# Layer 1's mixture of a vision tower: tokens sorted by expert group instead of every expert over every token

### What is the reference?

```python
def _gate(x, w_gate):                      # x: [T,H]
    scores = sigmoid(x @ w_gate.T)         # E = 16, G = 4, TOPK_G = 2, TOPK = 4
    sv = scores.reshape(T, G, E // G)
    group_scores = top_k(sv, 2)[0].sum(-1)
    top_groups = top_k(group_scores, TOPK_G)[1]
    allowed = zeros((T, G), bool).at[arange(T)[:, None], top_groups].set(True)
    masked = where(allowed[:, :, None], sv, -inf).reshape(T, E)
    _, idx = top_k(masked, TOPK)
    w = take_along_axis(scores, idx, axis=1)
    return w / (w.sum(-1, keepdims=True) + 1e-06), idx

weights, idx = _gate(x, w_gate)
combine = (one_hot(idx, E) * weights[..., None]).sum(1)
g = silu(einsum('th,efh->tef', x, w1_e))
u = einsum('th,efh->tef', x, w3_e)
routed = einsum('tef,ehf,te->th', g * u, w2_e, combine)
shared = silu(x @ w1_s.T) * (x @ w3_s.T) @ w2_s.T
h = layernorm(h + routed + shared)
```

### What was edited?

Block 3 is rewritten after layer 0's pattern. The norm of layer 1's attention leaves its result in xc instead of hP. Each token is scattered twice, once for each of its two groups, as a row of its 256 features and its 16 combine weights, into an internal tensor (grouped) sorted by group. There are 22 blocks of 128 rows (NB3). Each block reads its group number into a register, loads the group's four experts in one transfer of the size of one layer-0 expert, runs them side by side, and sums their four outputs by the rows' weights (one on ScalarE, three on VectorE). The two shared experts are computed over the ten token tiles on TensorE after the router's logits. The results are gathered, added, normalized as rows, and turned back to hP. The tensor grouped is cleared at the kernel's start, beside rows. Hunks left out renumber semaphore counts in later blocks, remove helpers that no longer have a use, and lay out the buffers.

```diff
-                    if layer == 0:
+                    if layer in (0, 2):
                         ins = v.tensor_tensor(xc[:, k, sl], xc[:, k, sl], rs[:, sl], ALU.mult)
                     else:
...
             clear = aT[:, :, :, :].rearrange("q k a t -> q (k a t)")[:, 0:8 * D]
-            cleared = inp["rows"].rearrange("(q y) d -> q (y d)", q=P)
+            cleared = {name: inp[name].rearrange("(q y) d -> q (y d)", q=P) for name in ("rows", "grouped")}
             nc.sync.dma_start(wA[:, tw.at:w0.at], inp["attn0"]).then_inc(attn0_loaded, 16)
             nc.sync.wait_ge(pads_zeroed, 4)
-            for at in range(0, NBLK * D, 8 * D):
-                n = min(8 * D, NBLK * D - at)
-                nc.sync.dma_start(cleared[:, at:at + n], clear[:, 0:n]).then_inc(rows_cleared, 16)
+            for name, at, n in CLEARED:
+                nc.sync.dma_start(cleared[name][:, at:at + n], clear[:, 0:n]).then_inc(rows_cleared, 16)
...
             v = nc.vector
             v.wait_ge(y_gathered[h], gathered)
+            lo, m = tiles[0][0], len(tiles)
             for k in range(2):
-                for i, n in tiles:
-                    ins = v.scalar_tensor_tensor(out=X[:, i, :], in0=at[k][:, i, :], scalar=weights[:, k, i:i + 1],
-                                                 in1=X[:, i, :], op0=ALU.mult, op1=ALU.add)
+                if weights is None:
+                    ins = v.tensor_tensor(X[:, lo:lo + m, :], X[:, lo:lo + m, :], at[k][:, lo:lo + m, :], ALU.add)
+                else:
+                    for i, n in tiles:
+                        ins = v.scalar_tensor_tensor(out=X[:, i, :], in0=at[k][:, i, :], scalar=weights[:, k, i:i + 1],
+                                                     in1=X[:, i, :], op0=ALU.mult, op1=ALU.add)
                 dve_then(ins)
...
+        G3, O3 = 4, 4
+        W3 = D + G3 * O3
+        NB3 = (2 * NT + G3 * (P - 1)) // P
+        NBA = NBLK + NB3
...
         def block3_sync():
-            ffn_sync(3, lambda sp: combine_sync(1, 16))
+            sp = nc.sync
+            sp.wait_ge(h_ready, NG * 4)
+            sp.dma_start(shared_w, inp["ffn1_shared"]).then_inc(sh_loaded, 16)
+            sp.wait_ge(router_dve, ROUTE3["groups"])
+
+            def weights(b):
+                n = NBLK + b
+                sp.wait_ge(ex_down, n - 3)
+                e = sp.value_load(eg3_i[0:1, b:b + 1], min_val=0, max_val=G3 - 1)
+                src = inp["ffn1"][bass.ds(e, 1)].rearrange("a q n -> q (a n)")
+                sp.dma_start(w1s[n % 4], src).then_inc(ex_full[n % 4], 16)
+
+            for b in range(4):
+                weights(b)
+            sp.wait_ge(rows_scattered, 2 * 16 * 2 * NTL)
+            for x, (lo, hi) in enumerate(XG3):
+                src = inp["grouped"][lo * P:hi * P, :].rearrange("(b q) d -> q b d", q=P)
+                sp.dma_start(xb3[:, lo:hi], src).then_inc(xg_loaded[x], 16)
+            for b in range(NB3):
+                if b + 4 < NB3:
+                    weights(b + 4)
+                sp.wait_ge(ex_out, NBLK + b + 1)
+                sp.dma_start(inp["yrows"][b * P:(b + 1) * P, :], ye3[:, b % 2, :]).then_inc(ye_stored[b % 2], 16)
 
         def block3_pe():
             pe = nc.tensor
             block_before(pe, 3)
-            logits_pe(g1_w, 16, 7)
-            pe.wait_ge(gate_exp, 1)
-
-            def turn_combine():
-                combine_pe(1, 16)
-                pe.wait_ge(combT_copied, 1)
-
-            ffn_pe(3, first_steps_done=turn_combine)
-            ln_pe(3)
...
+            def shared_up(i, n):
+                if i >= 2:
+                    pe.wait_ge(sh_hid, i - 1)
+                for part in range(2):
+                    for u in range(2):
+                        for k in range(KD):
+                            at = u * UNIT + (2 * part + k) * P
+                            mm = pe.matmul(PS[:, 2 * (i % 2) + part, u * P:u * P + n], shared_w[:, at:at + P],
+                                           xc[:, k, i * P:i * P + n], start=(k == 0), stop=(k == 1))
+                mm.then_inc(sh_up, 1)
+
+            def shared_down(i, n):
+                pe.wait_ge(sh_hid, i + 1)
+                if i >= 2:
+                    pe.wait_ge(sh_out, i - 1)
+                for u in range(2):
+                    at = u * UNIT + 4 * P
+                    mm = pe.matmul(PS[0:n, SHARED_BANK[i % 2], 0:D], h3[:, i % 2, u * P:u * P + n],
+                                   shared_w[:, at:at + D], start=(u == 0), stop=(u == 1))
+                mm.then_inc(sh_down, 1)
+
+            pe.wait_ge(sh_loaded, 16)
+            pe.wait_ge(router_act, ROUTE3["sigmoid"])
+            for i, n in TILES:
+                shared_up(i, n)
+                if i:
+                    shared_down(*TILES[i - 1])
...
+            def turn_x(b):
+
+                for x, (lo, hi) in enumerate(XG3):
+                    if b == lo:
+                        pe.wait_ge(xg_loaded[x], 32)
+                pe.wait_ge(ex_x_ready, NBLK + b - 1)
+                for k in range(KD):
+                    mm = pe.transpose(PS[:, 6 + b % 2, k * P:(k + 1) * P], xb3[:, b, k * P:(k + 1) * P], ident)
+                mm.then_inc(xe_ready, 1)
+
+            def up(b, part):
+                n = NBLK + b
+                if part == 0:
+                    pe.wait_ge(ex_full[n % 4], 16 * (n // 4 + 1))
+                    pe.wait_ge(ex_x_ready, n + 1)
+                    pe.wait_ge(ex_hid, n - 1)
+                for u in range(O3):
+                    for k in range(KD):
+                        at = u * UNIT + (2 * part + k) * P
+                        mm = pe.matmul(PS[:, 2 * (b % 2) + part, u * P:(u + 1) * P], w1s[n % 4][:, at:at + P],
+                                       xt3[:, b % 2, k, :], start=(k == 0), stop=(k == 1))
+                if part:
+                    mm.then_inc(ex_up, 1)
+
+            def down(b):
+                n = NBLK + b
+                pe.wait_ge(ex_hid, n + 1)
+                pe.wait_ge(ex_out, n)
+                for u in range(O3):
+                    at = u * UNIT + 4 * P
+                    mm = pe.matmul(PS[:, 4 + u // 2, u % 2 * D:(u % 2 + 1) * D], h3[:, b % 2, u * P:(u + 1) * P],
+                                   w1s[n % 4][:, at:at + D], start=True, stop=True)
+                mm.then_inc(ex_down, 1)
+
+            turn_x(0)
+            for b in range(NB3):
+                up(b, 0)
+                if b + 1 < NB3:
+                    turn_x(b + 1)
+                up(b, 1)
+                if b:
+                    down(b - 1)
+            down(NB3 - 1)
...
         def block3_act():
             a = nc.scalar
             block_before(a, 3)
-            a.wait_ge(gate_ready, 1)
-            a.activation(g_e, PS[:, 7, 0:256], ACT.Sigmoid).then_inc(gate_exp, 1)
-            ffn_act(3)
-            ln_act(3)
+            a.wait_ge(router_pe, ROUTE3["logits"])
+            a.activation(sc3.rearrange("q i e -> q (i e)"), PS[:, 7, 0:NTL * 16], ACT.Sigmoid).then_inc(router_act, 1)
+            for i, n in TILES:
+                a.wait_ge(r_x_ready, NTL + i + 1)
+                a.activation(x3[0:n, i, :], PS[0:n, i % 7, 0:D], ACT.Copy).then_inc(r_x_evac, 1)
+            for i, n in TILES:
+                a.wait_ge(sh_up, i + 1)
+                if i >= 2:
+                    a.wait_ge(sh_hid, i - 1)
+                a.activation(sg3[:, i % 2, 0:2 * P].rearrange("q (u n) -> q u n", u=2)[:, :, 0:n],
+                             PS[:, 2 * (i % 2), 0:2 * P].rearrange("q (u n) -> q u n", u=2)[:, :, 0:n],
+                             ACT.Silu).then_inc(sh_sg, 1)
+
+            def silu(b):
+                a.wait_ge(ex_up, NBLK + b + 1)
+                a.wait_ge(ex_hid, NBLK + b - 1)
+                a.activation(sg3[:, b % 2, :], PS[:, 2 * (b % 2), :], ACT.Silu).then_inc(ex_sg_ready, 1)
+
+            def first(b):
+                a.wait_ge(ex_down, NBLK + b + 1)
+                a.wait_ge(ye_stored[b % 2], 16 * ((NBLK + b) // 2))
+                a.activation(ye3[:, b % 2, :], PS[:, 4, 0:D], ACT.Identity, bias=zcol[:, 0:1],
+                             scale=ws3[:, b, 0:1]).then_inc(ex_first, 1)
+
...
+        def block3_pool():
+            po = nc.gpsimd
+            po.wait_ge(router_dve, ROUTE3["indices"])
+            po.wait_ge(r_x_evac, 2 * NTL)
+            for i, n in TILES:
+                for k in range(2):
+                    po.indirect_dma_start(inp["grouped"], bass.IndirectOffsetOnAxis(ap=at3[0:n, k, i:i + 1], axis=0),
+                                          X3[0:n, i, :], None, bounds_check=NB3 * P - 1,
+                                          oob_is_err=False).then_inc(rows_scattered, 16)
+            for y in range(2):
...
         def block3_dve():
             v = nc.vector
             block_before(v, 3)
-            ffn_begin_dve()
-            ffn_dve(3, gate3_dve())
-            ln_dve(3)
...
+            slot = slot3.rearrange("q e i -> q i e")
+            for k in range(2):
```

(145 more changed lines are left out.)

265 lines of the change are left out of this document (117 added, 148 removed).

### What does the profiler show before the change?

How to read it: one execution, slowest core, us unless ns; L and a number is a source line. 1 busy time by engine, 2 the same in 40 slices (tenths; PEclk the granted TensorE clock), 3 DMA queues, 4 the chain that set the end, 5 groups by cost and what they waited for, 6 DMA issues and landing times.

```text
span 1700.1 us, 27806 instructions
## 1 busy us (share of the span) xinstructions
PE 1332.5 (78%) x11170; PEld 1006.0 (59%) x11170; DVE 831.7 (49%) x1444; ACT 436.2 (26%) x785; POOL 304.3 (18%) x638
## 2 busy tenths in 40 slices
PE   7996499909889999897787878589889986119980
PEld 6775499907667777565565656457667765114440
DVE  2774122243366666325454546442488876811113
ACT  0433011115311111544233422321333324001211
POOL 2001300040000000315455554310000000041004
PEclk9996699959799999888777879889999997559995
DMA  6001788620022223100000000010200002329961
GB/s 243 2 3 72 256 305 311 237 79 1 0 73 71 94 71 100 56 1 1 1 2 1 2 1 2 1 53 0 84 2 3 2 8 83 162 67 364 420 266 46
DMA packets 40074, 150.69 MB, mean 89 GB/s; under 512 B 5415, under 2 KB 18240, under 8 KB 31514
## 3 DMA queue, kind: packets, MB, share of 16 engines
q1 hardware_dynamic: 36250, 142.76, 22.7%
q0 software_dynamic: 3712, 6.34, 1.2%
HBM read 137.40 MB, written 15.05 MB: 90 GB/s over the span
## 4 chain that ended last, share of the span: by engine, by line
PE 62%; DVE 15%; issue 8%; POOL 7%; ACT 4%; DMA 3%; SPq 1%; POOLq 0%; DVEq 0%; ACTq 0%
PE PS L894 11%; PE PS L1190 6%; PE PS L877 6%; PE PS L1202 3%; PE PS L2639 3%; DVE arena L686 2%; PE PS L1889 2%; PE PS L215 2%; PE PS L306 2%; PE PS L1862 1%; PE PS L504 1%; PE PS L1963 1%; PE PS L484 1%; PE PS L1944 1%; PE PS L1933 1%
## 5 line engine op out<-in xcount | busy, mean ns | idle before, releaser
L894 PE MATMUL PS<-hP,ring 128*128 128x296 f32 x768 | 211.3, 418 | 9.2 <-DVE hP L242 5.6
L894 PEld LDWEIGHTS PS<-hP,ring 128*128 128x128 f32 x768 | 146.7, 191 | 58.2 <-DVE hP L242 6.1
L877 PE MATMUL PS<-arena,ring 128*128 128x296 f32 x384 | 111.6, 413 | 2.6 <-DVE arena L945 2.6
L920 ACT ACTIVATE arena<-PS 128x296 f32<-128x296 f32 x96 | 40.0, 417 | 251.0 <-PE PS L894 251.0
L945 DVE TENSOR_TENSOR arena<-arena,PS 128x296 f32<-128x296 f32 x96 | 44.2, 462 | 106.0 <-ACT arena L920 105.8
L877 PEld LDWEIGHTS PS<-arena,ring 128*128 128x128 f32 x384 | 72.0, 188 | 27.4 <-DVE arena L945 2.5
L1889 PE MATMUL PS<-acc,arena 121*64 121x127 f32 x512 | 53.3, 393 | 42.8 <-issue 39.3
L2761 POOL DMA_INDIRECT rows<-arena x20 | 19.4, 971 | 363.0 <-DVE arena L2894 357.2
L1889 PEld LDWEIGHTS PS<-acc,arena 121*64 121x64 f32 x512 | 47.9, 208 | 45.9 <-issue 45.9
L2355 POOL TENSOR_SCALAR ring<-ring 128x2304 f32<-128x2304 int32 x2 | 12.1, 6039 | 255.4 <-DVE hP L242 255.4
L528 PE MATMUL PS<-arena 128*37 128x296 f32 x384 | 56.9, 419 | 0.0
(11 more groups left out here) (441 smaller groups left out, 2879.6 us busy)
## 6 DMA issues: line engine op xcount, KB each, us to landing
ring<-in_ffn SPq DMA_DIRECT2D x14, 1536.0 KB, 8.1
arena<-scratch SPq DMA_DIRECT2D x16, 592.0 KB, 5.1
wA<-in_ffn SPq DMA_DIRECT2D x6, 1536.0 KB, 7.6
spare<-in_ffn SPq DMA_DIRECT2D x6, 1536.0 KB, 8.6
ring<-in_experts SPq DMA_DIRECT2D x8, 1024.0 KB, 8.9
wA<-in_experts SPq DMA_DIRECT2D x8, 1024.0 KB, 12.3
hP<-in_experts SPq DMA_DIRECT2D x16, 512.0 KB, 14.2
ring<-in_ffn SPq DMA_DIRECT2D x18, 384.0 KB, 3.0
```

Source lines behind the costliest of these rows:

```text
L877: mm = pe.matmul(PS[:, 4 + 2 * (g % 2) + c, 0:GN], ring[:, s, at:at + P], hact[:, x % 2, :], start=(u == 0), stop=(u == U - 1))
L894: mm = pe.matmul(PS[:, 2 * (x % 2) + b, 0:GN], ring[:, s, at:at + P], hgroup(k, g), start=(k == 0), stop=(k == KD - 1))
```

### How long did it take before?

| | |
|---|---|
| time, median of 3 runs | 1699.62 us (1698.85 to 1702.29) |
| the profiled execution: its own time, its span | 1701.87 us, 1700.1 us |
| mean granted TensorE clock | 0.876 |
| busy: TensorE (PE), VectorE (DVE), ScalarE (ACT), GpSimd (POOL) | 78%, 49%, 26%, 18% |
| HBM read, written | 137.40 MB, 15.05 MB |

### What happened to the run time?

New time over old: 0.9835, so faster.

The kernel takes 1673.37 us (median of 4 runs, 1671.72 to 1674.91), against 1700.95 us for the kernel before beside it: ratio 0.9835, 95% interval 0.9814 to 0.9857, that is 27.6 us less. The profiled execution has a span of 1670.3 us and took 1672.45 us itself.

The account below looks back on a forecast made before the run. TensorE was taken to bound layer 1's mixture: 26 + 30 + 125 + 43 = 224 us against 258.8, 35 us less, some 5 us given back, making 1670 us, range 1655 to 1690.

Parts of the forecast that it names:

- TensorE sets the pace of a block: Layer 1's new expert loop: same matmuls and weights as a layer-0 block, so the same cost, 5.66 us each.
- Copying layer 0's stretches: Layer 1's whole new stage: priced from layer 0's scattered mixture, already timed in the trace before; 224 us against 258.8.
- Routing: From the norm's end to the first scatter: sigmoid, group choice and top four in small VectorE steps, 26 us.
- scatter and load: From first scatter to the first block's input: 20 scatters, then the load, 30.1 us, shared experts beside it.
- gather to hP: From last block's output to hP: gather, norm and turn, 44.3 us in layer 0, about 1 us less here, 43.
- The loop: From the first block's input to the last block's output: 22 blocks of 5.66 us, 124.6 us.
- the three weighted sums fit under TensorE: VectorE in each new block: its three weighted sums fit under the block's TensorE time, adding nothing.
- The reserve of 5 us: Some 5 us given back from the 35 us saving, for the shared experts and a slower granted clock.
- a tail of the shared experts: Beside scatter and load: shared experts need some 28 us, so at most some 5 us shows.
- a slower clock after the gather: Behind the idle gather: a slower granted clock, sharing the some 5 us given back.
- The way to a slower kernel: Single down buffer and sums stretch blocks to 7.3 us, 36 us more, shared experts 10: 1715 us; slower, chance 0.07.

### Why was the prediction right, and which term of it was off?

**The main cause.** Layer 1's mixture was 72 TensorE steps of 3.0 us (one expert over 296 tokens), 216 us, and is now 22 TensorE blocks of 5.52 us (four experts over 128 sorted rows), 121.4 us: 94.6 us less. Of these, 24 us are the shared experts' eight steps, which now run beside the scatter; the other 70.6 us are routed experts, each token meeting eight of them instead of 16. Most of the gain is paid back in stretches where TensorE has little or nothing to do. Ahead of the loop the new kernel spends 26.4 us on routing and 30.2 us on scatter and load, 56.6 us, where the old one had 27.3 us outside its steps and its norm: 15.7 us of router ahead of the first step and the rest between and behind the steps, the longest of it 5.6 us in which the routed experts' weights per token are turned (258.8 less 216 less the norm's 15.5, from the last sum at 684.4 to 699.9 us). Behind the loop it spends 43.4 us on gather, norm and turn instead of those 15.5 us. The loop's own start and end add 7.0 us (128.4 less 121.4). Sum: -94.6 + 29.3 + 27.9 + 7.0 = -30.4 us; the two stages differ by 30.3 us, and the medians by 27.6 us. The old steps' 3.0 us are read from the trace alone; the new blocks' 5.52 us and the price of sorting were also tried by leaving parts out.

**TensorE sets the pace of a block: right.** The prediction gave a new block the price of a layer-0 block, because TensorE has the same matmuls in both. With 12 instead of 22 blocks the time from the first block's hidden product to the last block's is 58.9 instead of 114.0 us, 5.51 us for each block left out, and the kernel took 1615.52 us instead of 1673.37 (one run). With 18 of the 22 weight loads left out the kernel took 1672.02 us, DMA fell from 0.88 to 0.07 busy and the stage changed by 0.3 us: not the weights' transfers. With the sums on VectorE left out the time inside the loop stayed too (below, at the loop). That it is TensorE itself is read from its row: no idle time in 75 us. The new blocks leave it next to no slack: its weight loads are busy 72.1 of 75 us, against 30.2 of 40 us in the old loop, where 296 rows of tokens pass for each 128 x 128 weight instead of 128. Per row and expert a new block still costs about the same, 10.8 ns (5.52 us for 512) against 10.1 ns (3.0 us for 296). The busy share of weight loads is the measure that the Trainium skill, "Perfetto Trace Analysis", section "Identifying the Most-Contended Engine", asks for instead of the busy time of matmuls, and the trace agrees: matmuls read full in both loops, and weight loads tell them apart.

**Copying layer 0's stretches: right for three of four.** The prediction took each stretch of the new stage from layer 0's mixture in the trace before. Routing was taken as 26 us and measured 26.4, scatter and load 30.1 and 30.2, gather to hP 43 and 43.4.

**The loop: mis-sized, 124.6 us forecast, 128.4 measured.** The prediction multiplied layer 0's mean of 5.66 us by 22 and said that the three weighted sums fit under TensorE. They do within the loop: with one accumulated sum in place of four weighted ones the time from first to last hidden product stayed (114.2 against 114.0 us). But they are in the open at its end, where the last down product waits for the sums of the block before and is followed by its own: 7.5 us from the last hidden product to the last output against 4.4 us without them, and the stage was 3.0 us shorter. Of the rest, 0.5 us is the mean: layer 0's loop is 26 blocks of 5.52 us and 3.7 us of start and end (147.2 in all); the mean spread these 3.7 us over 26 blocks, and 22 blocks with the full 3.7 us are 125.1 us.

**The reserve of 5 us: near the 3.8 us that the loop took more, but wrong in its causes.** The prediction gave back 5 us for a tail of the shared experts and a slower clock after the gather. There is no tail: without the shared experts the stage is 228.5 us, the same. Nor does the clock cost more than before: in the first 20 us behind the stage the granted clock is 0.76 in both kernels, with TensorE busy 19.4 us in both, and from there to the end the kernel runs 999.6 us, 1000.2 before. At the loop's start the clock is indeed low (the first 16 matmul instructions take 3.69 us instead of 1.95), but in layer 0's loop they take 3.75 us, so the copied price held that already. What used up the reserve was the loop, most of it at its end. That the forecast of 1670 us came within 3.4 us of the measured 1673.37 is therefore partly luck: a reserve for two costs that did not come covered one that had been left out, the sums at the loop's end.

**Why it isn't more.** The sorted rows cost GpSimd 1.28 us for each of 20 scatters and about 1.3 us for each of 20 gathers. But neither is the only strand. With ten scatters the kernel took 1666.61 us, and the first block's input came 25.6 us after the first scatter instead of 30.2, because the shared experts, which end at almost the same moment as 20 scatters, then hold the loop. With ten scatters, ten gathers and no shared experts the kernel took 1654.42 us, and the stage fell by 17.0 us, 11.7 on the way out and only 6.7 on the way back, where VectorE's norm and the landing of the gathers came to the fore (the loop was 1.0 us longer, and the routing 0.4).

**The way to a slower kernel**, blocks stretched to 7.3 us by their sums and shared experts in the open, did not come: blocks keep 5.52 us.

### What carries over to other kernels?

Where a kernel already has the same structure for another layer, read the new stage off it stretch by stretch, but take the pace from the steady middle of a loop and add its start and end as terms of their own, with every extra step behind the last block in the open. Sparse routing removes products in proportion to the blocks and adds a toll of routing, scatter and gather that doesn't shrink with them: with ten blocks fewer the scatter and load still took 29.9 us and the way back 43.3. Here 94.6 us less in the loop became 30 us of saved time, as 64.2 us went to the toll and the loop's own start and end; by that, an estimate, a change that took 64 us out of the loop, two thirds of this one, would have gained nothing. By the same estimate the routed experts' 70.6 us alone would have left some 6 us; the other 24 come from the shared experts' new place. Work that doesn't depend on the sort, such as the shared experts, is free beside the scatter only up to the scatter's length: with ten scatters instead of 20 the shared experts held back the first block.

### What did the runs show of the hardware that was not expected?

TensorE's granted clock was low behind some short waits and not behind others. Between the last down product of the shared experts and the first block TensorE was idle from 493.2 to 498.2 us, and the block's first 16 matmul instructions then took 3.69 us; windows of clock and busy time:

```profile
499.00:503.00 4.00, 3.52 (x16) 3.55 (x17) 0.38 (x1) 0.00 (x0) 0.00 (x0) 0.50 1.11 353
503.00:507.00 4.00, 4.00 (x38) 4.00 (x37) 1.55 (x4) 0.60 (x1) 0.00 (x0) 1.00 0.65 206
```

0.50 is 1.2 GHz and 1.00 is 2.4 GHz. After 39 us without any work, in the kernel without shared experts, the same 16 took 3.46 us, so 25 us of shared experts just ahead made no gain behind a 5 us gap. With half of the scatters the gap was 0.5 us, and they took 2.02 us. At the loop's end TensorE waits 2.31 us for the sums: the down products behind that took 1.97 us with 22 blocks, at a clock of 1.00, and 3.64 us with 12, at 0.50, after the same wait. What makes the difference between these two is not shown.

Indirect gathers landed late where plain loads filled the DMA engines. With ten gathers the first five had landed 5.7 us after the last of them was issued, in a stretch in which layer 2's weights (1152 KB each of two loads, 1089 KB of another) were on their way; windows of that kernel (POOL's busy time stands last before the clock; the last two columns are the DMA share and GB/s):

```profile
620.00:625.00 5.00, 0.00 (x0) 0.00 (x0) 0.00 (x0) 0.00 (x0) 3.78 (x5) 0.50 0.99 344
625.00:630.00 5.00, 0.00 (x0) 0.00 (x0) 0.00 (x0) 0.00 (x0) 3.99 (x4) 0.50 1.01 396
630.00:635.00 5.00, 0.00 (x0) 0.00 (x0) 4.58 (x7) 0.00 (x0) 0.92 (x1) 0.50 0.16 47
```

The sums start at 630.35 us, as the load of the DMA engines ends. With 20 gathers, where the DMA share had fallen to 0.37 in the us before the last of the first ten was issued (642.8 us), the sums started 1.8 us behind it. That the loads delay the gathers is read from these times and wasn't tried by moving them. The Trainium skill, "DMA: Bandwidth & Descriptors", section "Queues, rings and completion order", says that a DMA engine takes turns between the queues that have work for it; the shares of 0.99 and 1.01 show the engines full in that stretch, which fits, but no row here shows the turns themselves.
